# Second image's keys and query stacked inside SBUF, and nine images' statistics moved to GpSimd, in the prologue of an attention and sweep kernel

### What does this kernel compute?

```python
def layer0(x):                      # x: (104, 128, 16, 16), 4 samples of 26 images
    xn = _gn(x)                     # group norm: 32 groups of 4 channels, over 4 x 256 values
    q, k, v = xn @ wq.T + bq, xn @ wk.T + bk, xn @ wv.T + bv
    # each image asks 3 or 4 neighbouring images of its sample (idx, msk)
    scores = einsum("btqhd,btkhd->bthqk", q, k[idx]) / sqrt(32)       # 4 heads
    return x + (softmax(scores + key_bias) @ v[idx]) @ w_out.T + b_out
def layer1(x):                      # four sweeps of a 9-tap convolution over rows and columns
    return x + propagate_x4(_gn(x))
```

### Which lines change?

Image numbers are positions in a core's list. Query 1 is image 2, its keys are images 0, 4, 5 and 6.

1. For these five the three rows of the stack are copied straight from `parts` by three DMAs each (128 KB each), in place of one write to DRAM (256 KB) and two reads (256 and 128 KB).
2. The nine last images' channel sums are made by GpSimd, in halving additions, right after its memsets: mean, deviation, square, mean of squares. VectorE's nine BATCH_NORM_STATS2 and its stage 0 are gone.
3. The table of these nine is made in slots -1 (group averages taken), 0 and 1, in place of -5 to -2. Its average bank moves from ps_t[0] to ps_o[1], and the values of images 8 and 10 go to ps_k.

```diff
-LAST_STAGES = {-5: 0, -4: 1, -3: 2, -2: 3}
-LAST_ROOT_SLOT = -3
+LAST_STAGES = {-1: 1, 0: 2, 1: 3}
+LAST_ROOT_SLOT = 0
...
-            return ps_k if which >= Y_TABLE else ps_t[0] if which == 2 else ps_m[M_RING - 1]
+            return ps_k if which >= Y_TABLE else ps_o[1] if which == 2 else ps_m[M_RING - 1]
...
-            return ps_o[1] if j < EARLY and (j % 2 == (j < EARLY - 3)) else ps_k
+            return ps_o[1] if j < EARLY - 3 and j % 2 else ps_k
...
                             sp.wait_ge(s_lo, JOB_OF[first // 2, j] + 1)
+                            if (first == 0 and j in DIRECT_KEYS) or (first == 2 and j == DIRECT_QUERY):
+                                stack, at = (kstack, PLACE[j]) if first == 0 else (qstack, 1)
+                                landed = s_ks[j] if first == 0 else s_qs[1]
+                                for row, part in enumerate((0, 1, 0) if first == 0 else (0, 0, 1)):
+                                    sp.dma_start(stack_rows(stack, at, row, 1),
+                                                 parts[:, j % PARTS_RING, first + part, :].bitcast(F32)
+                                                 ).then_inc(landed, 16)
+                                continue
...
+            step_of(nc.gpsimd.tensor_tensor(folded, x_all[:, late, 0:L // 2], x_all[:, late, L // 2:L], ALU.add))
+            sums_of(folded, L // 2, last_means[:, :])
+            step_of(nc.gpsimd.tensor_tensor(last_means[:, :], last_means[:, :], per_pixel[:, :], ALU.mult))
+            nc.gpsimd.tensor_tensor(work[:, 0, late], last_means[:, :], last_means[:, :], ALU.add).then_inc(s_late, 1)
+            step_of(nc.gpsimd.tensor_tensor(apart, x_all[:, late, :],
+                                            last_means[:, :].unsqueeze(2).to_broadcast([128, count, L]), ALU.subtract))
+            step_of(nc.gpsimd.tensor_tensor(apart, apart, apart, ALU.mult))
+            sums_of(apart, L, last_means[:, :])
+            step_of(nc.gpsimd.tensor_tensor(last_means[:, :], last_means[:, :], per_pixel[:, :], ALU.mult))
+            step_of(nc.gpsimd.tensor_tensor(last_means[:, :], last_means[:, :], last_means[:, :], ALU.add))
+            nc.gpsimd.tensor_tensor(work[:, 1, late], last_means[:, :], last_means[:, :], ALU.add).then_inc(s_late, 1)
...
                     dve.wait_ge(s_avg, 2 * which + 1)
+                    if which == 2:
+                        dve.wait_ge(s_late, 2)
...
-                    statistics(range(EARLY, N))
-                    norm_tables(2, LAST_STAGES[s], TABLES[2], stats, norm)
...
                     max_rows_product(0, s)
-                    pe.wait_ge(s_lo, 4)
-                    group_average(2, 0, TABLES[2])
...
-                            pe.wait_ge(s_ks[j], 32)
-                    at_least(pe, s_qs[q % Q_RING], 32 * (q // Q_RING + (q % Q_RING > 0)))
+                            pe.wait_ge(s_ks[j], keys_landed(j))
+                    at_least(pe, s_qs[q % Q_RING], query_landed(q))
...
-                        pe.wait_ge(s_norm, len(TABLES))
...
-                if s == -4:
-                    group_average(2, 1, TABLES[2])
+                if s in (-2, -1):
+                    if s == -2:
+                        pe.wait_ge(s_v, 8)
+                    group_average(2, s + 2, TABLES[2])
...
+                    if JOB_SLOT[s] == 7:
+                        pe.wait_ge(s_norm, len(TABLES))
```

More of the change, by code:

```diff
@@ L260, in values_at, with keys_landed, query_landed @@
     return [divmod(s - 2, 8), divmod(s - 1, 8)] if s % 2 == 0 else []
+DIRECT_KEYS = [j for j in KEYS[1] if K_JOB[j]]
+DIRECT_QUERY = QUERY[1]
+assert QUERY.index(DIRECT_QUERY) == 1 and all(j < PARTS_RING for j in DIRECT_KEYS + [DIRECT_QUERY])
+def keys_landed(j):
+    return 48 if j in DIRECT_KEYS else 32
+def query_landed(q):
+    return 32 * (q // Q_RING + (q % Q_RING > 0)) + (16 if q % Q_RING == 1 else 0)
 def at_least(engine, semaphore, count):
@@ L296, in build @@
         warm = sb(ctx, "warm", [128, 512])
+        per_pixel = sb(ctx, "per_pixel", [128, N - EARLY])
+        last_means = sb(ctx, "last_means", [128, N - EARLY])
         parts = sb(attention, "parts", [128, PARTS_RING, 4, L], F32R)
@@ L343, in build @@
         s_var = sem("channel_variances_made")
+        s_late = sem("last_images_statistics_made")
+        s_tree = sem("pool_statistics_step")
         s_veps = sem("group_variance_plus_eps_made")
@@ L545, in _ @@
                 for p in range(1, OWN):
-                    if s == QUERY_SLOT[p]:
+                    if s == QUERY_SLOT[p] and p > 1:
                         sp.wait_ge(s_wq[QUERY[p]], 16)
@@ L555, in _ @@
                 for j in range(N):
-                    if s != STACK_SLOT[j]:
+                    if s != STACK_SLOT[j] or j in DIRECT_KEYS:
                         continue
@@ L598, in _, with step_of, sums_of @@
             pool.wait_ge(s_ones, PLACES + 1)
+            pool.memset(per_pixel[:, :], 1.0 / L).then_inc(s_tree, 1)
+            steps = [1]
+            def step_of(ins):
+                steps[0] += 1
+                ins.then_inc(s_tree, 1)
+                pool.wait_ge(s_tree, steps[0])
+            def sums_of(folded, width, result):
+                while width > 2:
+                    width //= 2
+                    step_of(nc.gpsimd.tensor_tensor(folded[:, :, 0:width], folded[:, :, 0:width],
+                                                    folded[:, :, width:2 * width], ALU.add))
+                step_of(nc.gpsimd.tensor_tensor(result, folded[:, :, 0], folded[:, :, 1], ALU.add))
+            late = slice(EARLY, N)
+            count = N - EARLY
+            folded = sums[:, :, :].rearrange("c a b -> c (a b)")[:, 0:count * (L // 2)].rearrange("c (i l) -> c i l", l=L // 2)
+            apart = y_all[:, 0:count, :]
+            for j in range(EARLY, N):
+                pool.wait_ge(s_x[x_dma(j)], 16)
+            step_of(nc.gpsimd.tensor_tensor(folded, x_all[:, late, 0:L // 2], x_all[:, late, L // 2:L], ALU.add))
[9 more added lines that the diff above has]
+            nc.gpsimd.tensor_tensor(work[:, 1, late], last_means[:, :], last_means[:, :], ALU.add).then_inc(s_late, 1)
             def add_pairs(d, first, stop):
@@ L667, in hi_parts @@
                 for at, (kind, j) in enumerate(JOBS[n]):
-                    if (kind, j - PARTS_RING) in JOB_OF:
+                    if kind == 0 and j - PARTS_RING in DIRECT_KEYS:
+                        act.wait_ge(s_ks[j - PARTS_RING], 48)
+                    elif kind == 1 and j - PARTS_RING == DIRECT_QUERY:
+                        act.wait_ge(s_qs[1], 48)
+                    elif (kind, j - PARTS_RING) in JOB_OF:
                         act.wait_ge((s_wr, s_wq)[kind][j - PARTS_RING], 16)
@@ L853, in _ @@
                     lo_parts(LO_SLOT[s])
-                if s > -5 and s in LAST_STAGES:
+                if s in LAST_STAGES:
                     norm_tables(2, LAST_STAGES[s], TABLES[2], stats, norm)
@@ L994, in group_average @@
                 n = images.stop - images.start
-                pe.wait_ge((s_mean, s_var)[k], which + 1)
+                if (which, k) == (2, 0):
+                    pe.wait_ge(s_late, 1)
+                else:
+                    pe.wait_ge((s_mean, s_var)[k], which + (k == 1 or which < 2))
                 mm(average_bank(which)[:, 32 * k:32 * k + n], cst[:, AVG:AVG + 128], work[:, k, images],
@@ L1079, in k_and_q @@
                     at_least(pe, s_lo, max(used, default=0))
+                    if kq_bank(n) is ps_k:
+                        pe.wait_ge(s_v, EARLY)
                 else:
@@ L1181, in _ @@
                         pe.wait_ge(s_ob2, 1)
-                    if j == EARLY - 2:
+                    if j == EARLY - 3:
                         pe.wait_ge(s_mc, 1)
```

### What does the profiler show before the change?

The page is one execution under the profiler, slowest core; times in us unless marked ns, Lnnn a source line. Parts: engine busy times, 40 slices in busy tenths (PEclk is TensorE's granted clock), DMA queues, the critical chain, the costliest instruction groups (busy, mean ns, idle before and its releaser), DMA issues.

```text
span 390.9 us, 13020 instructions; the slowest of 8 cores (389.5 to 390.9 us)
## 1 busy us (share of the span) xinstructions
PE 374.9 (96%) x5480; PEld 308.2 (79%) x5480; DVE 311.9 (80%) x869; ACT 153.7 (39%) x325; POOL 185.3 (47%) x165
## 2 busy tenths in 40 slices
PE   7996999999999999999999998999999989999997
PEld 3565977777777777778676645999999989999996
DVE  3899978889988887987989987777777767777775
ACT  1793376666666675566455766300000000000000
POOL 8400086995999999699595000122211101114442
PEclk9999699999999999999999999999999999999999
DMA  7459738543413303312100004000000000000111
GB/s 175 162 144 228 196 96 255 108 127 101 132 40 104 107 17 96 110 44 69 41 3 2 3 2 158 27 4 2 4 4 3 2 4 3 3 3 8 56 53 69
DMA packets 14341, 27.04 MB, mean 69 GB/s; under 512 B 1690, under 2 KB 10090, under 8 KB 14154
## 3 DMA queue, kind: packets, MB, share of 16 engines
q1 hardware_dynamic: 14246, 26.19, 23.9%
q10 hardware_dynamic: 36, 0.02, 0.0%
HBM read 16.78 MB, written 9.31 MB: 67 GB/s over the span
## 4 chain that ended last, share of the span: by engine, by line
PE 80%; DVE 13%; issue 2%; ACT 2%; DMA 1%; SPq 1%; DVEq 0%
PE ps_t L1232 14%; PE ps_t L1022 12%; PE ps_m L1232 12%; PE ps_o L1232 11%; PE ps_m L1008 11%; PE ps_o L1154 10%; DVE row_max L805 4%; PE ps_o L1049 3%; PE ps_k L1085 2%; DVE sums L520 2%; DMA cst<-small_dram 1%; DVE stats L799 1%; PE ps_o L1170 1%; DVE recip L885 1%; PE ps_k L1186 1%
## 5 line engine op out<-in xcount | busy, mean ns | idle before, releaser
L805 DVE TENSOR_REDUCE row_max<-ps_m 128x1 f32<-128x512 f32 x208 | 122.9, 637 | 19.5 <-PE ps_m L1008 18.6
L714 ACT ACTIVATE probs<-ps_t 128x512 f32<-128x512 f32 x177 | 96.7, 598 | 57.1 <-PE ps_t L1022 55.8
L520 POOL TENSOR_TENSOR sums<-sums,probs 128x1024 f32<-128x1024 f32 x36 | 85.6, 2378 | 5.2
L1008 PE MATMUL ps_m<-kstack,qstack 96*128 96x256 f32 x384 | 81.9, 296 | 0.7 <-DVE row_max L805 0.5
L1022 PE MATMUL ps_t<-qstack,kstack 98*128 98x256 f32 x354 | 81.2, 313 | 0.1
L520 POOL TENSOR_TENSOR sums<-probs 128x1024 f32<-128x1024 f32 x22 | 52.3, 2379 | 52.1 <-ACT probs L714 52.0
L617 POOL COPY state<-before 128x104 f32<-128x104 f32 x44 | 12.1, 274 | 121.6 <-DVE before L972 121.6
L1022 PEld LDWEIGHTS ps_t<-qstack,kstack 98*128 98x128 f32 x354 | 55.4, 190 | 16.9 <-issue 11.6
L1008 PEld LDWEIGHTS ps_m<-kstack,qstack 96*128 96x128 f32 x384 | 61.5, 195 | 4.0 <-DVE row_max L805 3.3
L1154 PE MATMUL ps_o<-probs,v 128*32 128x256 f32 x768 | 51.8, 385 | 0.1
L1232 PE MATMUL ps_o<-before,w_pairs 128*64 128x91 f32 x960 | 47.7, 241 | 0.0
(11 more groups left out here) (141 smaller groups left out, 459.0 us busy)
## 6 DMA issues: line engine op xcount, KB each, us to landing
parts_of_k_and_q<-parts SPq DMA_DIRECT2D x29, 256.0 KB, 3.0
kstack<-parts_of_k_and_q SPq DMA_DIRECT2D x17, 256.0 KB, 3.6
qstack<-parts_of_k_and_q SPq DMA_DIRECT2D x12, 256.0 KB, 3.6
kstack<-parts_of_k_and_q SPq DMA_DIRECT2D x17, 128.0 KB, 3.6
x_all<-x_dram SPq DMA_DIRECT2D x4, 512.0 KB, 8.7
w_later<-sweep_dram SPq DMA_DIRECT2D x1, 1728.0 KB, 8.2
qstack<-parts_of_k_and_q SPq DMA_DIRECT2D x12, 128.0 KB, 3.3
out_dram<-out_cols SPq DMA_DIRECT2D x3, 416.0 KB, 2.4
```

Of the source, the lines that this page charges most:

```text
L520: engine.tensor_tensor(sums[:, place, :], first, probs[:, tile % P_RING, :], ALU.add).then_inc(s_add[adder], 1)
L714: nc.scalar.activation(probs[:, n % P_RING, 512 * half:512 * half + 512], score_bank(2 * n + half)[0][:, :], ACT.Exp, scale=SCALE).then_in ...
L805: vec.tensor_reduce(row_max[:, p % 2, w, half:half + 1], ps_m[m % M_RING][:, 0:n * L], AX.X, ALU.max).then_inc(s_mr, 1)
L1008: last = mm(ps_m[m % M_RING][:, L * k:L * k + L], qstack[0:PARTS, p % Q_RING, h, 128 * qt:128 * qt + 128], kstack[0:PARTS, PLACE[j], h, :] ...
```

### How long did it take before?

| | |
|---|---|
| time, median of 3 | 392.71 us |
| profiled execution: its time, span | 392.68 us, 390.9 us |
| slowest core and range of the eight | core 5; 389.5 to 390.9 us |
| busy PE, DVE, ACT, POOL | 374.9, 311.9, 153.7, 185.3 us |
| chain that ended last | PE 80%, DVE 13%, issue 2%, ACT 2%, DMA 1% |

### Did it help?

Change in run time: -0.34%.

The changed kernel takes 391.56 us, the median of 8 runs, against 392.75 us for the kernel before (8 runs): a ratio of 0.9966, 95% interval 0.9955 to 0.9976. It is 1.2 us faster, where 3.7 us were forecast, and the time lies just above the forecast range.

The account below looks back on a forecast made before the run. TensorE was taken as busy nearly all the time from 46 us on, so slot 0's gain reaches the end. Slot 0's 3.4 us, up to 0.8 for clock, less about 0.5 for the table: 3.7 us, 389.0 us, range 387.3 to 391.3.

Parts of the forecast that it names:

- The wait of 3.33 us for the statistics: Prologue: TensorE idles 3.33 us for VectorE's nine statistics and first means; removed, query 1's row scores start about 35.2, not 38.8.
- the copies would be there by 35.2 us: Prologue: direct copies save the DRAM round trip, so query 1's stacks were taken to have landed when row scores start.
- GpSimd done at 40 to 41 us: Prologue: GpSimd, free at about 15 us, needs 21.2 us for 9,200 elements plus 3.8 us for 25 operations.
- The two rows that the forecast read: Profile rows for GpSimd's cost, 2379 ns for 1024 elements and 457 for 128, read as 2.3 ns an element plus 0.15 us.
- 6.4 had been summed: Row scores at 35.2 us to slot 0 at 41.6: three VectorE slots to 39.4, GpSimd until 41, stage 1 0.6 us.
- Slot 0 at 41.6 us against 45.05: End of the prologue: slot 0 starts after GpSimd's statistics and VectorE's 0.6 us stage 1, 3.4 us gained.
- up to 0.8 us gained from slot 0 on: From slot 0 on: full clock, in place of the halved clock behind the old wait, gains up to 0.8 us.
- 0.5 us lost to the table's last stages: Slots 0 and 1: last stages of the nine images' table, between the exponentials, cost about 0.5 us.
- The strongest way to end slower: Slot -1: GpSimd takes 30 us or more, VectorE and TensorE stall until 46, clock halves: about 394.5 us; slower overall 0.08.

### Why the direction was right and the gain only a third of the forecast

The main cause of the small gain: the statistics were not free on GpSimd. While one of its instructions that read SBUF ran, VectorE's operations with two SBUF operands, and its SBUF-to-SBUF tensor_scalar, could not run, and two of these lie on the critical path 16 to 35 us into the kernel. They are a square of 7 columns in a norm table, held 1.91 us by GpSimd's first addition (the fold) where it takes 0.17 us alone, and the minus identity, 1.39 us where it takes 0.22.

Four runs bear on it. With the square and the sum behind it reading one operand from PSUM, the minus identity made by ScalarE, and GpSimd's work untouched, the kernel was 3.8 us faster than the kernel before (403.95 against 407.73 us), where the change as it stands was 1.35 us faster on the same chip (406.38 us). With the work taken out of GpSimd it was 4.2 us faster (403.28 against 407.45 us). With the work added to the kernel before and used by nobody it was 2.9 us slower (410.36 against 407.45 us). The cores that kept the full clock say the same (medians over all runs): 390.2 us for the kernel before on one of the two chips, 386.1 with the work taken out, 393.3 with it added; 390.3 for the kernel before on the other, 388.5 for the change as it stands, 386.8 with the operands altered. The two alterations were made together, so the share of each is known from its durations only.

The forecast of 3.7 us was about right for a change without this interference, in part by luck: two misses of its sum, 0.6 us too early and 1.0 us too slow, nearly cancel there.

The rule is in the Trainium skill, "SBUF — State Buffer", section "Who interferes with whom", and these traces agree with it. A square of two SBUF operands was held 1.91 us beside a fold that reads SBUF, and took 0.17 us once one operand came from PSUM. An operation of two SBUF operands at 14.00 us, beside a memset, which only writes SBUF, took 0.17 us.

Point by point ("slot 0" is where query 0's first scores start, the end of the prologue):

- **The wait of 3.33 us for the statistics is removed, so query 1's row scores start at about 35.2 us in place of 38.8: the failed step.** The wait is removed, and they started at 38.96 us. The forecast carried the kernel's first 35 us over unchanged, although GpSimd, idle there before, was now at work. Between the two traces (slowest core each) the maxima of query 0 came 3.90 us later (38.04 against 34.14 us): about +1.74 for the held square, +1.32 for 24 matmuls at the low clock behind TensorE's 1.91 us idle time, +1.17 for the held minus identity, +0.2 for smaller ones, and -0.5 because this core was that much ahead when it reached the square (16.11 against 16.62 us).
- **The removed wait and both parts of the change.** The copies inside SBUF alone, with the statistics left on VectorE, left the time at 407.46 us against 407.45: the wait for the statistics ended later than theirs. That the copies would be there by 35.2 us was nearly right: freed of the other waits, TensorE waited 0.7 us and started the row scores at 35.84 us (GpSimd's work taken out) and 35.90 us (operands altered).
- **GpSimd done at 40 to 41 us: sized a little too long.** It took 23.4 us and was done at 38.77 us. Two operations of 2304 elements took 4.03 us each, where 2.3 ns an element gave 5.3; the narrow ones took 0.28 us each from start to start, where 0.15 us had been added. The two rows that the forecast read (2379 ns for 1024 elements, 457 ns for 128) lie on a line of 2.15 ns an element and 0.18 us an operation, not 2.3 and 0.15, and GpSimd has 23 operations and one small memset in place of 25; 9,198 elements come to about 24 us by that line. VectorE did not wait for it in slot -1, which gave back about 1.0 us: from the row scores to slot 0 it took 5.45 us, where 6.4 had been summed.
- **Slot 0 at 41.6 us against 45.05.** Measured 44.41 us: 3.8 us late by the first point, 1.0 us back by the third. With the operands altered it was 41.31 us on a core whose clock held.
- **Clock: up to 0.8 us gained from slot 0 on, 0.5 us lost to the table's last stages.** From slot 0 to the end it was 345.2 us against 345.85, 0.66 us gained; 0.3 had been summed. No run parts the two terms. But the clock's other loss was missed. The forecast named a fall of the clock only behind a late GpSimd, and it fell instead behind the held square, on four of eight cores. A core whose clock held started slot 0 at 42.93 us, 1.48 us before the slowest.
- **The strongest way to end slower, a late GpSimd.** It did not happen. It is real all the same: with GpSimd's wide operations cut in thirds, done at 42.93 us, VectorE stood idle 2.96 us, the clock fell to 0.79 between 44 and 60 us, and the kernel was 1.8 us slower than before (409.29 against 407.45 us).

Left open: what the statistics' move would bring without the copies, what each of the two alterations brings alone, and how much faster copies would add.

### What carries over to other kernels?

Work moved to an idle GpSimd can be paid for by VectorE operations with two SBUF operands, and SBUF-to-SBUF tensor_scalars, that meet it while it reads SBUF: list those on the critical path in that stretch before taking the move as free, and feed one operand from PSUM, or give the operation to ScalarE. In this profile such a wait was not shown as idle: compare the duration of the same small operation in the two traces, and see whether it ends with a GpSimd instruction. Shorter GpSimd instructions shortened the square's wait from 1.91 to 0.82 us, but they made GpSimd's result 4.2 us later; here that lost more than it won.

### What did the runs show of the hardware that was not expected?

- The held square was over 0.02 to 0.03 us after the end of the one GpSimd instruction that ran, on all eight cores, and ahead of GpSimd's next: on core 0 the fold ends at 17.99 us, the square at 18.02 us, and GpSimd's next starts at 18.07 us.
- A wait of TensorE of about 2 us could halve its clock (1.2 GHz in place of 2.4) or not: in one execution of the changed kernel it fell on the cores that waited 1.91, 2.21, 2.34 and 2.48 us behind the held square, and did not on one that waited 2.06 us. In another execution of the same kernel it fell after 1.66 us on one core and did not after 2.10 us on the next. In an execution with VectorE's operands altered it fell after waits of 0.77 and 0.85 us ahead of query 1's row scores, and did not after 0.71 and 0.76 us on two other cores.
- GpSimd takes 4.03 us for 2304 elements when one operand is broadcast or both are the same (1.75 ns an element), and 2.62 us for 1152 elements from two different places (2.27 ns an element).
